# A graph layer and a slice-attention block on one core: where the diagonal's matmuls stand in TensorE's order

## The chip, the cores and the metric

One core of a Trainium2 chip (trn2) runs the whole program. The metric is the device time of one execution in microseconds. The kernel before takes 1691.5 us (median of three runs, 1691.38 to 1692.77).

## What is computed

The inputs are x (8192 x 128) and a dense matrix adj (8192 x 8192, 256 MB in float32). The first half is a graph layer, and adj, which is by far the most data, is read in it alone; the second half (slice attention with a small state-space mixer) works on the result.

```python
x = x + _L0_gnn_ref(_layernorm(x, axis=-1), adj, L0_gnn_W)
x = x + _L0_ffn_ref(_layernorm(x, axis=-1)[None], ...)[0]
# _L0_gnn_ref(x, adj, W):
A_hat = adj + jnp.eye(adj.shape[0], dtype=adj.dtype)
d_inv_sqrt = jnp.sum(A_hat, axis=1) ** (-0.5)
A_norm = d_inv_sqrt[:, None] * A_hat * d_inv_sqrt[None, :]
out = jax.nn.relu(A_norm @ (x @ W.T))
```

A column j of adj can enter the product only once row j's sum (its degree) is known, since the rows of x are scaled by it.

## The kernel before, in words

**Blocks, units and pieces.** adj is cut into 8 x 8 blocks of 1024 x 1024. A *unit* (K, h, J) is half a block: 512 rows (half h of row block K) by 1024 columns (block J), and it is loaded in two *pieces* of 256 x 1024, 1 MB each, numbered n in the order in which all engines take them. A piece lies in one of five slots of `raw`. VectorE (DVE) turns both pieces of a unit (`turn`, L1044) into one of three buffers of `turned`; TensorE (PE) then contracts the unit: eight matmuls (`matmul`, L677; the profile records each as two, so 16 records a unit) add `support(J)` times the turned unit to one of four accumulators `acc`.

**Two readings.** The degrees of row block K need all of its 8192 columns, the scaled rows `support(J)` need the degrees of J. So the first reading goes over the row blocks K = 0 to 7 and reads each whole: columns J below K are turned and contracted, the diagonal block J = K is turned, and of columns above K only the sums are taken (an "N" piece, loaded by SP's queue, L596; a turned "C" piece is loaded by POOL's queue, L1478, four DMAs each). For K = 0 and 2 (`HELD`) the two units right of the diagonal are turned too and held in `store`. The second reading, in another order, reads again and contracts what lies above the diagonal.

**From one row block to the next.** The last pieces of row block K are its two diagonal units (K,0,K) and (K,1,K). When all of its pieces are summed, DVE makes small matrices of the sums, PE's `degrees(K)` (L706 to L724) adds them up, ScalarE (ACT) takes a root (`degree_root`), and DVE scales `support(K)` (`degree_scale`, L1123, L1129) after the first two pieces of row block K+1. Only then can the diagonal be contracted (`deg_v` "scaled" in `matmul`, L674).

**Who waits for whom.** PE takes its work in the order that `plan_readings` (L125) writes down: `order.waiting` holds units that are turned but not yet placed, `contract` places the oldest. DVE may turn a unit into a buffer only when PE has contracted that buffer's unit before (`mm_done`, L1043). A slot of `raw` is loaded again when DVE and ACT are through with its piece (`piece_v`, `piece_a`; L1469 to L1472 and L591 to L593). ACT takes row sums of every piece in order (`row_sums`, L895); in between it saves the accumulators of a finished row block (`save_sums`, L926), and in row blocks 0 and 1 it copies 17 weight tiles, W0 to W16, that PE has transposed (`weight`, L682; `copy_weight`, L914: tile w is copied behind piece n = 12 + 2w). SP loads weight w behind piece n = 9 + 2w, and from w = 4 on only when PE has transposed weight w - 4 (L583, L584).

**The order at the end of a row block.** The turned buffers go round in order 0, 1, 2, but the diagonal units are kept back: they go to `carried` (L182) and are placed behind the next row block's first unit (L166 to L169):

```python
            if J < K:
                order.waiting.append(u)
                order.waiting += carried
                carried = []
            elif J == K:
                diagonal.append(u)
```

So from row block 5 to 6 PE's order is: `degrees(5)`, (5,1,4), (6,0,0), (5,0,5), (5,1,5), (6,1,0). The buffers are taken in the order (5,1,4), (5,0,5), (5,1,5), (6,0,0): unit (6,0,0) goes into the buffer of (5,1,4), unit (6,1,0) into that of (5,0,5), unit (6,0,1) into that of (5,1,5).

Of the kernel before, what the change touches and what calls it, by code (L numbers as in the profile page):

```python
# [73 lines left out]
def spread(a, b):  # L74
    marks = [((i + 0.5) / len(a), 0, v) for i, v in enumerate(a)] + [((i + 0.5) / len(b), 1, v) for i, v in enumerate(b)]
    return [v for _, _, v in sorted(marks)]
# [48 lines left out]
def plan_readings(blocks, ring):  # L125

    first, second, order = [], [], TensorOrder()
    buf_user, seq = {}, 0  # L130
    carried = []
    held_before = []
    weights = 0

    def take(u, buf):
        u.buf = buf
        u.buf_before = buf_user.get(buf)
        buf_user[buf] = u

    for K in range(blocks):  # L140
        last = K + 1 if K in HELD else K
        sums = [("N", h, r, J) for J in range(last + 1, blocks) for h in range(2) for r in range(2)]
        below = [("C", h, J) for J in range(K) for h in range(2)]
        keep = [("H", h, K + 1) for h in range(2)] if K in HELD else []
        row, diagonal, held = [], [], []
        for item in sums[:LEAD] + spread(keep + below, sums[LEAD:]) + [("C", h, K) for h in range(2)]:
            if K <= 1:

                while weights < WEIGHTS and W_FROM + 2 * weights < ring.n:
                    order.items.append(("weight", weights, K - 1))  # L150
                    weights += 1
            if item[0] == "N":
                _, h, r, J = item
                row.append((None, [ring.piece("N", K, h, r, J, None)]))
                continue
            kind, h, J = item
            u = Unit(K, h, J, J == 0, J == last, (2 * K + h) % 4)
            row.append(ring.unit(u))
            if kind == "H":
                take(u, ("held", h))  # L160
                held.append(u)
            else:
                take(u, ("turned", seq % TURNED))
                seq += 1
            order.free(u.buf_before)
# [6 lines that stand above are left out]
            while len(order.waiting) > 1:  # L172
                order.contract()
        first.append(row)
        order.degrees(K, weights)
        if held_before:

            order.waiting += held_before
            while order.waiting:
                order.contract()  # L180

        carried = diagonal  # L182
        held_before = held
    for f in range(2, 2 * blocks):
        I, h = block_of(f, blocks), f % 2
        start = I + 2 if I in HELD else I + 1
        for J in range(start, blocks):
            u = Unit(I, h, J, J == start, J == blocks - 1, (f - 2) % 3)
            i = len(second)
            second.append((f, *ring.unit(u)))  # L190
            take(u, ("turned", (i + seq) % 2))
            if i == 1:
                order.waiting += carried
            order.waiting.append(u)
            while order.waiting:
                order.contract()
    return first, second, order, diagonal[-1].m + 1
# [6 lines left out]
def block_of(f, blocks):  # L204

    order = [blocks - 1, blocks - 3, blocks - 2] + list(range(blocks - 4, -1, -1))
    return order[f // 2]


def gnn_slice_ffn(nc, x, adj, gnn_W, W_fx, b_fx, W_x, b_x, W_slice, b_slice, temperature, in_w, conv_w,  # L210
# [4 lines left out]
    TILES = N // P  # L215
    ring = Ring()
    first_plan, second_plan, pe_plan, m_first = plan_readings(NB, ring)
    pe_order, m_all = pe_plan.items, pe_plan.m
    n1 = sum(len(pieces) for row in first_plan for _, pieces in row)
# [1366 lines left out]
```

## Time and profile before

| | |
|---|---|
| median of three runs | 1691.5 us |
| the profiled execution | 1691.42 us, of it span 1689.7 us |
| PE busy / share | 1217.3 us / 72% |
| DVE busy / share | 1123.2 us / 66% |
| POOL busy / share | 915.3 us / 54% |
| ACT busy / share | 710.1 us / 42% |
| read from HBM, mean rate | 407.30 MB, 253 GB/s over the span |
| row block 0 ends (its degrees begin on PE) | 124.35 us |
| row blocks 1 to 7 end | 239.63, 368.11, 486.04, 615.07, 745.61, 877.31 and 1014.3 us |
| second reading (from the end of row block 7) | its last matmul starts at 1530.2 us |
| the rest | to 1689.7 us |

The span is the time from the first to the last instruction. Every row block has 32 pieces and so 32 MB. A row block's end is the place where PE starts the `degrees` matmuls (L715), which wait for DVE's last small matrix, which waits for all pieces. The first reading is thus a chain of eight stretches that can't overlap by more than the pieces that fit into five slots.

### The profile page before, as it was taken

How to read it: one execution, taken by the hardware profiler on the slowest of the kernel's cores; microseconds unless marked ns; L12 is line 12 of the kernel's file. 1: busy time of each engine (PE TensorE's matmuls, PEld its weight loads, DVE VectorE, ACT ScalarE, POOL GpSimd, SP SyncE). 2: the span in 40 equal slices, each digit the busy share in tenths (PEclk: the TensorE clock that was granted, in tenths of full speed). 3: DMA queues.
4: the chain of work that ended last, by engine and by line, in shares of the span. 5: the costliest groups of instructions: out<-in, count | busy, mean ns of one | idle time of the engine just before them, and what ended most of it. 6: DMA issues, size and time to landing. Idle time of an engine off the chain costs nothing. (4 is left out here: it accounts for less than half of the span.)

```text
span 1689.7 us, 13616 instructions
## 1 busy us (share of the span) xinstructions
PE 1217.3 (72%) x3106; PEld 572.7 (34%) x3106; DVE 1123.2 (66%) x1364; ACT 710.1 (42%) x3025; POOL 915.3 (54%) x1210
## 2 busy tenths in 40 slices
PE   2114232827549739749958968899999999996698
PEld 1012011313224314324323424444444444442454
DVE  5555455665864875866976993688777777675544
ACT  3443434452524553552552650154444445445111
POOL 2121233433524544645764883689999989964101
PEclk9999656958869869969979988999999999998589
DMA  8998897897986987996995995888989879958555
GB/s 304 387 334 298 301 296 227 275 302 239 332 269 190 322 265 205 311 279 186 295 290 151 292 291 165 239 258 269 278 267 271 268 242 278 282 167 180 107 119 155
DMA packets 241840, 430.26 MB, mean 255 GB/s; under 512 B 88136, under 2 KB 138440, under 8 KB 241760
## 3 DMA queue, kind: packets, MB, share of 16 engines
q0 software_dynamic: 148992, 273.76, 55.5%
q1 hardware_dynamic: 92768, 155.64, 28.4%
q8 instruction: 25, 0.41, 0.1%
q14 instruction: 55, 0.45, 0.1%
HBM read 407.30 MB, written 20.97 MB: 253 GB/s over the span
## 5 line engine op out<-in xcount | busy, mean ns | idle before, releaser
L1478 POOL DMA_DIRECT2D raw<-in_adj x1024 | 728.9, 719 | 602.4 <-DVE turned L1044 298.1
L677 PE MATMUL acc<-turned,store 128*128 128x512 f32 x1984 | 911.3, 616 | 113.4 <-DVE turned L1044 107.9
L1044 DVE STREAM_TRANSPOSE turned<-raw 128x2048 f32<-128x2048 f32 x248 | 567.1, 2296 | 258.8 <-PE acc L677 258.8
L677 PEld LDWEIGHTS acc<-turned,store 128*128 128x128 f32 x1984 | 389.8, 198 | 614.8 <-issue 571.4
L906 ACT ACTIVATE x_in<-raw 128x256 f32<-128x256 f32 x608 | 245.1, 404 | 359.9 <-DMA raw<-in_adj 269.6
L1063 DVE TENSOR_REDUCE part_c<-raw 128x3 f32<-128x768 f32 x152 | 142.6, 938 | 72.4 <-DMA raw<-in_adj 71.3
L972 ACT ACTIVATE turned<-turned,neg_mx 128x64 f32<-128x64 f32 x512 | 170.4, 337 | 35.5 <-POOL turned L1521 35.2
L1059 DVE TENSOR_REDUCE part_n<-raw 128x1 f32<-128x1024 f32 x104 | 122.5, 1203 | 57.7 <-DMA raw<-in_adj 57.6
L715 PE MATMUL bank_d<-mid,row_st 128*128 128x4 f32 x32 | 7.9, 352 | 211.9 <-DVE nat L1117 211.9
L902 ACT ACTIVATE x_in<-raw 128x1024 f32<-128x1024 f32 x104 | 109.8, 1056 | 84.9 <-DMA raw<-in_adj 80.1
L906 ACT ACTIVATION_READ_ACCUMULATOR x_in<-raw 128x1 f32 x608 | 113.4, 187 | 0.0
L972 ACT ACTIVATION_READ_ACCUMULATOR turned<-turned,neg_mx 128x1 f32 x512 | 97.5, 190 | 0.0
L1527 POOL TENSOR_TENSOR turned<-turned 128x512 f32<-128x512 f32 x64 | 82.7, 1293 | 5.0
L965 ACT ACTIVATE xnT<-bank_ab 128x128 f32<-128x128 f32 x64 | 17.7, 277 | 156.3 <-PE bank_ab L753 156.3
L1521 POOL TENSOR_TENSOR turned<-turned,rden 128x512 f32<-128x512 f32 x64 | 67.5, 1054 | 26.5 <-DVE rden L1267 16.6
L715 PEld LDWEIGHTS bank_d<-mid,row_st 128*128 128x128 f32 x32 | 7.4, 322 | 217.8 <-issue 217.8
L690 PE MATMUL bank_d<-ident,store 128*128 128x128 f32 (+2 forms) x68 | 16.8, 395 | 77.8 <-ACT late L912 64.0
L767 PE MATMUL bank_ab<-turned,store 128*128 128x512 f32 x128 | 68.4, 619 | 4.4 <-POOL turned L1521 4.4
L906 ACT ACTIVATE nat<-raw 128x256 f32<-128x256 f32 x152 | 60.8, 400 | 0.0
L880 PE MATMUL acc<-turned,nat 128*128 128x512 f32 x128 | 58.9, 605 | 0.7 <-ACT nat L1029 0.7
L983 ACT ACTIVATE nat<-bank_d,dcol 128x128 f32<-128x128 f32 x64 | 18.3, 368 | 97.7 <-PE bank_d L744 97.7
L1557 POOL DMA_DIRECT2D out_x<-turned x16 | 12.2, 760 | 70.0 <-DVE turned L1455 70.0
(215 smaller groups left out, 875.3 us busy)
## 6 DMA issues: line engine op xcount, KB each, us to landing
raw<-in_adj POOLq DMA_DIRECT2D x1024, 256.0 KB, 6.3
raw<-in_adj SPq DMA_DIRECT2D x104, 1024.0 KB, 9.5
sw_dram<-turned SPq DMA_DIRECT2D x64, 256.0 KB, 4.5
raw<-sw_dram SPq DMA_DIRECT2D x64, 256.0 KB, 7.2
store<-in_x SPq DMA_DIRECT2D x32, 128.0 KB, 7.6
x_in<-in_x SPq DMA_DIRECT2D x16, 256.0 KB, 5.8
out_x<-turned POOLq DMA_DIRECT2D x16, 256.0 KB, 3.9
store<-in_L_ffn_hy_in_w SPq DMA_DIRECT2D x9, 256.0 KB, 12.6
```

Source lines behind the costliest of these rows:

```text
L677: ins = pe.matmul(acc[b][:, :], support(u.J)[:, w, :], columns(u)[:, w, :], start=(u.first and w == 0), stop=(u.last and w == NW - 1), ski ...
L767: pe.matmul(bank_b[:, :], xn[:, q % XN, :], sw[:, q % 2, :], start=(q == 0), stop=(q == TILES - 1), skip_group_check=True).then_inc(tt_don ...
L880: ins = pe.matmul(acc[r % 4][:, :], M_sb[:, w, :], sw_t[:, r % 4, w, :], start=(w == 0), stop=(w == NW // 2 - 1))
L902: act.activation(junk_of(p, None), raw[:, p.slot, 0:BK], ACT.Copy, accum_out=part_n[:, p.K % 2, T4 * p.h + 2 * p.r, p.J:p.J + 1]).then_inc ...
L906: ins = act.activation(junk_of(p, u), raw[:, p.slot, u * WC:(u + 1) * WC], ACT.Copy, accum_out=part_c[:, p.K % 2, UP * (2 * p.h + p.r) + u ...
L972: ins = act.activation(expd[:, q % 2, h * G:(h + 1) * G], logit[:, q % 2, h * G:(h + 1) * G], ACT.Exp, scale=-1.0, bias=neg_mx[:, q % 2, h ...
L1044: dve.transpose(columns(u)[:, :, p.r * PR:(p.r + 1) * PR].rearrange("p w (u q) -> p u w q", q=Q), raw[:, p.slot, :].rearrange("p (u w q) - ...
L1059: dve.tensor_reduce(part_n[:, p.K % 2, T4 * p.h + 2 * p.r + 1, p.J:p.J + 1], raw[:, p.slot, BK:2 * BK], AX.X, ALU.add).then_inc(piece_v, 1)
L1063: dve.tensor_reduce(part_c[:, p.K % 2, at + ACT_U:at + UP, p.J:p.J + 1], raw[:, p.slot, :].rearrange("p (u c) -> p u c", c=WC)[:, ACT_U:UP ...
L1478: pool.dma_start(raw[Q * a:Q * (a + 1), p.slot, :], src).then_inc(g_in[p.slot], 16)
L1521: pool.tensor_tensor(s3, expd[:, q % 2, :].rearrange("p (h g) -> p h g", h=H), rden[:, q % 2, :].unsqueeze(2).to_broadcast([P, H, G]), ALU ...
L1527: pool.tensor_tensor(sw_sum, sw_sum, sw[:, q % 2, :], ALU.add).then_inc(sw_done.sem, 1)
```

## The change

Behind the degrees of row blocks 0 to 5 the diagonal's two units (with the held ones, where there are some) are placed at once, ahead of the next row block's first unit. For K = 6 and 7 nothing moves.

```diff
@@ -173,13 +173,14 @@
                 order.contract()
         first.append(row)
         order.degrees(K, weights)
-        if held_before:
-
-            order.waiting += held_before
+        if K < blocks - 2:
+
+            order.waiting += held_before + diagonal
             while order.waiting:
                 order.contract()
-
-        carried = diagonal
+        else:
+
+            carried = held_before + diagonal
         held_before = held
     for f in range(2, 2 * blocks):
         I, h = block_of(f, blocks), f % 2
```

No instruction is added or removed. On DVE, ACT, SP and POOL all instructions stand as before; the values that their waits for `mm_done` use follow the new order. On PE the order changes at six places.

PE from `degrees(5)` on, before. `acc2` and `acc3` behind `deg_v` are the diagonal units (5,0,5) and (5,1,5), a wait for `row_done` marks the first unit of a half of row block 6, (6,0,0) into `acc0` and (6,1,0) into `acc1`; the first unit, into `acc3`, is (5,1,4):

```order
L723 MATMUL bank_d<-nsum,ident 128x8
L677 MATMUL acc3<-turned,store 128x512 [waits piece_v,deg_v]
L677 MATMUL acc3<-turned,store 128x512 x7
L677 MATMUL acc0<-turned,store 128x512 [waits piece_v,row_done]
L677 MATMUL acc0<-turned,store 128x512 x7
L677 MATMUL acc2<-turned,store 128x512 [waits piece_v,deg_v]
L677 MATMUL acc2<-turned,store 128x512 x7
L677 MATMUL acc3<-turned,store 128x512 [waits piece_v,deg_v]
L677 MATMUL acc3<-turned,store 128x512 x7
L677 MATMUL acc1<-turned,store 128x512 [waits piece_v,row_done]
```

The same place in the changed kernel, where lines behind 182 have a number one higher:

```order
L724 MATMUL bank_d<-nsum,ident 128x8
L678 MATMUL acc3<-turned,store 128x512 [waits piece_v,deg_v]
L678 MATMUL acc3<-turned,store 128x512 x7
L678 MATMUL acc2<-turned,store 128x512 [waits piece_v,deg_v]
L678 MATMUL acc2<-turned,store 128x512 x7
L678 MATMUL acc3<-turned,store 128x512 [waits piece_v,deg_v]
L678 MATMUL acc3<-turned,store 128x512 x7
L678 MATMUL acc0<-turned,store 128x512 [waits piece_v,row_done]
L678 MATMUL acc0<-turned,store 128x512 x7
L678 MATMUL acc1<-turned,store 128x512 [waits piece_v,row_done]
```

The unit that waits for `row_done` into `acc0` has moved behind the two diagonal units; row blocks 1 to 4 end in the same way (behind 1 and 3 the two held units come first, in both kernels).

PE behind `degrees(0)`, before. L690 are the transposes of the weights W11 to W16, `acc0` and `acc1` the diagonal units (0,0,0) and (0,1,0), `acc2` is (1,0,0):

```order
L690 MATMUL bank_d<-ident,store 128x128 [waits deg_a,c_copied,w_landed2]
L690 MATMUL bank_d<-ident,store 128x128 x3
L677 MATMUL acc2<-turned,store 128x512 [waits piece_v,deg_v]
L677 MATMUL acc2<-turned,store 128x512 x7
L677 MATMUL acc0<-turned,store 128x512 [waits piece_v,deg_v]
L677 MATMUL acc0<-turned,store 128x512 x7
L690 MATMUL bank_d<-ident,store 128x128 [waits deg_a,c_copied,w_landed3]
L690 MATMUL bank_d<-ident,store 128x128 x3
L690 MATMUL bank_d<-ident,store 128x8 [waits deg_a,c_copied,w_landed0]
L690 MATMUL bank_d<-ident,store 128x8 x3
L677 MATMUL acc1<-turned,store 128x512 [waits piece_v,deg_v]
```

The same place in the changed kernel:

```order
L724 MATMUL bank_d<-nsum,ident 128x8
L678 MATMUL acc0<-turned,store 128x512 [waits piece_v,deg_v]
L678 MATMUL acc0<-turned,store 128x512 x7
L678 MATMUL acc1<-turned,store 128x512 [waits piece_v,deg_v]
L678 MATMUL acc1<-turned,store 128x512 x7
L691 MATMUL bank_d<-ident,store 128x128 [waits deg_a,c_copied,w_landed3]
L691 MATMUL bank_d<-ident,store 128x128 x3
```

Both diagonal units now stand ahead of all six transposes W11 to W16 (the rows behind), and (1,0,0) behind them; before, W11 to W14 came first, and W15 and W16 stood between the two diagonal units.

## Rows read from the trace of the kernel before

**Rows 1.** Busy time by stretch: PE, PEld, DVE, ACT, POOL, PEclk, DMA share, GB/s.
```profile
745.00:877.00 132.00, 105.73 (x238) 46.83 (x238) 101.42 (x107) 64.17 (x297) 85.36 (x122) 0.89 0.89 250
1014.00:1545.00 531.00, 511.71 (x1320) 236.35 (x1319) 371.37 (x494) 218.55 (x1136) 434.62 (x530) 0.98 0.84 247
```

**Rows 2.** Who waited for whom: total us, times, longest us.
```profile
POOL raw L1478 <- DVE turned L1044: 298.1, 67, 18.7
...
DVE turned L1044 <- PE acc L677: 258.8, 62, 21.1
```

**Rows 3.** Timeline of PE behind degrees(5): start, us, work [idle before <-releaser].
```profile
748.59 10.08 PE L677 MATMUL acc<-turned,store 128*128 128x512 f32 x16
764.23 36.13 PE L677 MATMUL acc<-turned,store 128*128 128x512 f32 x79 [5.55 <-DVE turned L1044]
```

**Rows 4.** Timeline of DVE there: first pieces of units (6,0,0), (6,1,0) and (6,0,1).
```profile
758.72 2.31 DVE L1044 STREAM_TRANSPOSE turned<-raw 128x2048 f32<-128x2048 f32 x1 [7.27 <-PE acc L677]
...
780.23 2.31 DVE L1044 STREAM_TRANSPOSE turned<-raw 128x2048 f32<-128x2048 f32 x1 [15.31 <-PE acc L677]
...
787.09 2.31 DVE L1044 STREAM_TRANSPOSE turned<-raw 128x2048 f32<-128x2048 f32 x1 [0.67 <-PE acc L677]
```

**Rows 5.** Timeline of POOL there: loads of pieces n = 199 and n = 201.
```profile
761.34 2.84 POOL L1478 DMA_DIRECT2D raw<-in_adj  x4 [8.77 <-DVE turned L1044]
782.83 2.84 POOL L1478 DMA_DIRECT2D raw<-in_adj  x4 [18.66 <-DVE turned L1044]
```

**Rows 6.** Busy time by stretch, columns as in rows 1: transfers running short, and full.
```profile
128.00:148.00 20.00, 4.19 (x16) 2.67 (x15) 10.11 (x9) 8.77 (x23) 5.66 (x8) 1.00 1.03 361
164.00:180.00 16.00, 13.48 (x38) 5.92 (x36) 5.23 (x11) 7.56 (x15) 2.70 (x4) 1.00 0.52 180
308.00:324.00 16.00, 15.03 (x36) 6.49 (x35) 11.81 (x16) 5.40 (x16) 2.88 (x4) 1.00 0.49 152
396.00:412.00 16.00, 16.00 (x39) 7.13 (x38) 8.95 (x7) 2.53 (x5) 6.99 (x10) 1.00 0.59 148
524.00:532.00 8.00, 8.00 (x20) 3.61 (x19) 4.36 (x3) 4.21 (x20) 0.00 (x0) 1.00 0.34 88
636.00:664.00 28.00, 28.00 (x64) 12.34 (x63) 13.88 (x10) 9.41 (x39) 7.69 (x11) 0.95 0.53 172
664.00:740.00 76.00, 52.16 (x111) 21.62 (x109) 62.10 (x67) 37.52 (x166) 46.44 (x67) 0.85 1.05 308
772.00:792.00 20.00, 20.00 (x48) 8.80 (x47) 11.11 (x7) 5.41 (x23) 7.97 (x12) 1.00 0.40 115
792.00:876.00 84.00, 64.89 (x149) 27.52 (x147) 77.98 (x81) 47.03 (x220) 66.29 (x94) 0.93 1.05 293
```

**Rows 7.** Timeline of PE behind degrees(2), degrees(3) and degrees(4).
```profile
386.04 29.35 PE L677 MATMUL acc<-turned,store 128*128 128x512 f32 x64 [5.55 <-DVE turned L1044]
...
513.61 34.60 PE L677 MATMUL acc<-turned,store 128*128 128x512 f32 x80 [0.69 <-ACT store L931]
...
632.40 40.19 PE L677 MATMUL acc<-turned,store 128*128 128x512 f32 x86 [5.55 <-DVE turned L1044]
```

**Rows 8.** Timeline of DVE behind degrees(1) and degrees(3): units (2,1,0) and (4,1,0).
```profile
312.15 2.31 DVE L1044 STREAM_TRANSPOSE turned<-raw 128x2048 f32<-128x2048 f32 x1 [11.07 <-PE acc L677]
...
527.64 2.31 DVE L1044 STREAM_TRANSPOSE turned<-raw 128x2048 f32<-128x2048 f32 x1 [21.09 <-PE acc L677]
```

**Rows 9.** Timeline of PE, ACT, SP in row block 1: transposed weights, their copies, a load.
```profile
127.84 1.09 PE L690 MATMUL bank_d<-ident,store 128*128 128x128 f32 x4 [0.36 <-ACT rsq L924]
...
154.03 15.57 PE L677 MATMUL acc<-turned,store 128*128 128x512 f32 x32 [17.47 <-DVE turned L1044]
...
128.97 0.60 ACT L912 ACTIVATE late<-bank_d 128x512 f32<-128x512 f32 x1 [0.23 <-PE bank_d L690]
...
170.07 0.60 ACT L912 ACTIVATE late<-bank_d 128x512 f32<-128x512 f32 x1 [14.50 <-PE bank_d L690]
...
128.96 0.34 SPq L588 DMA_DIRECT2D store<-in_L_ffn_out_w  x1
```

## The prediction

> **What bounds the kernel now.** I read the busy time by stretch first. In the second reading PE is busy for 511.7 of 531 us; it is the bound there, and the change touches nothing of it [rows 1]. In the first reading no engine is: between the degrees of row blocks 5 and 6 PE is busy for 105.7 of 132 us, DVE for 101.4, and the transfers have a share of 0.89, where a full stretch shows 1.03 to 1.05 [rows 1, 6]. So a row block is a chain of 32 transfers with holes in it. The waits say who makes holes: POOL's loads stand 298.1 us for DVE's turning, and DVE's turning stands 258.8 us for PE's contraction [rows 2]. The chain is: PE contracts late, a turned buffer stays taken, DVE can't turn, a slot of `raw` stays taken, no load is issued.
>
> At the end of row block 5 this can be followed step by step. PE contracts (5,1,4) from 748.59 to 758.67, then stands 5.55 us for unit (6,0,0) to be turned, then runs through [rows 3]. DVE turns the first piece of (6,0,0) at 758.72 and that of (6,1,0) only at 780.23, having stood 15.31 us for PE; that of (6,0,1) follows at 787.09, again on PE [rows 4]. Those two need the buffers of the diagonal units (5,0,5) and (5,1,5), which PE does after (6,0,0): 780.23 and 787.09 are just their ends. The diagonal could have been contracted from 758.67 on, as its scaled rows are ready by then (DVE's scaling lies ahead of the turning of (6,0,0)). POOL issues piece 199 at 761.34 and piece 201 at 782.83, 18.66 us late [rows 5], and from 772 to 792 the transfers have a share of 0.40. After that it is 1.05 up to the row block's end [rows 6]: nothing that was lost comes back.
>
> **The change, part by part.** No instruction is added or removed; PE's order moves, at six places. A unit costs PE 34.60 us / 80 records x 16 = 6.92 us at the higher level of its clock [rows 7]. In the new order the buffers come free in the order in which DVE takes them again: DVE may turn (6,1,0) one unit earlier and (6,0,1) one unit earlier, and PE does the diagonal while DVE turns (6,0,0). What the path gains is the transfer time that was lost, as long as the transfers are full again up to the row block's end. Lost is the stretch x (1 - share / 1.04):
>
> - Row block 1 to 2: (2,1,0) stands 11.07 us for PE, which does (2,0,0) before (1,0,1), though the latter waits only for row block 1's degrees [rows 8]. 308 to 324 us: 16 x (1 - 0.49/1.04) = **8.5 us** [rows 6]. ACT's saving of row block 1's sums also comes sooner; that is in the same stretch.
> - 2 to 3: 396 to 412 us, 16 x (1 - 0.59/1.04) = **6.9 us** [rows 6]; PE stood 5.55 us for (3,0,0) [rows 7].
> - 3 to 4: PE doesn't stand here, it runs through the held units, (4,0,0) and the diagonal [rows 7], yet (4,1,0) stands 21.09 us [rows 8]; it gets its buffer one unit, 6.92 us, sooner. Part of the hole belongs to ACT, which waits for the held units' sums, and stays. I count only 524 to 532 us: 8 x (1 - 0.34/1.04) = **5.4 us** [rows 6].
> - 4 to 5: 636 to 664 us, 28 x (1 - 0.53/1.04) = 13.7 us; 5 to 6: 772 to 792 us, 20 x (1 - 0.40/1.04) = 12.3 us [rows 6]. In these PE is behind afterwards: it gains only its 5.55 us [rows 3, 7] and the slow start behind them (36.13 us for 79 records that cost 34.17 at 34.60/80 each: 2.0 us; 40.19 for 86: 3.0 us [rows 3, 7]), so 7.5 and 8.5 us, and DVE will stand for it by a microsecond or two some more times. Of the transfers' 26.0 us I take nine tenths, **23.4 us**.
> - 6 to 7 and 7 to the second reading: nothing moves.
>
> The sixth place costs something. Behind `degrees(0)` PE now does (0,0,0) and (0,1,0) before it transposes W11. Queued behind that: ACT copies W11 at 128.97, before the row sums of piece 35; SP loads weight 15 at 128.96, as soon as W11 is transposed, and piece 41 stands behind it in its queue [rows 9]. The two units took 15.57 us where they are the first after a pause [rows 9] (that stretch holds (1,0,0) and (0,0,0), the same work). So W11 comes at about 129.3 + 15.6 = 145 instead of 127.84, and ACT stands 16 to 17 us. The loads from piece 40 on need ACT's earlier pieces. What is in flight, 38 and 39, is about 2 MB, 5.8 us at the 361 GB/s of 128 to 148 us [rows 6], so the transfers run dry at about 137 and start again at about 149.5: 12.5 us lost. In return ACT no longer stands 14.50 us for W15 behind (1,0,0) and (0,0,0) [rows 9], and the hole of 164 to 180 us goes, 16 x (1 - 0.52/1.04) = 8.0 us [rows 6]. Net **-4.5 us**; between 0 (ACT's two waits, 16.5 and 14.5, are nearly alike) and -16 (both units at the lower of the clock's two levels, 1.2 instead of 2.4 GHz: twice 13.84 us).
>
> Sum: 8.5 + 6.9 + 5.4 + 23.4 - 4.5 = 39.7 us off the profiled execution's 1691.4 us (it agrees with the median, 1691.5): **1651.7 us**. Ends: all holes full, 46.8 with no loss in row block 1, gives 1644.6 (a little less if ACT's part of the hole in row block 4 goes too); the rivals give the other end.
>
> **The rivals.**
>
> *PE takes over as the bound.* If in row blocks 3, 5 and 6 not the transfers but PE's chain decides, only PE's idle time goes: 3 x 5.55 and the slow starts of 2.0, 3.0 and 1.7 us (29.35 for 64 records [rows 7]), 23.3 us; nothing in row block 4, where PE didn't stand; row block 2's 8.5 stays, the loss of 4.5 too: 27.3 us, **1664 us**. For it: a unit costs 6.92 us on PE, and 2.1 MB at 293 GB/s [rows 6] take 7.2 us, so they are close. Against it: the transfers are the slower of the two, and PE is busy for 64.9 of 84 us there while they are full. Chance 0.11.
>
> *The weights' wait is dearer.* With both units at the lower level, the loss is 16 instead of 4.5 us: **1663 us**. For it: units behind a pause have started slowly above. Against it: the 15.57 us hold only 1.7 us of slow start (32 records at 34.60/80 are 13.84 us). Chance 0.06.
>
> *Transfers make good what they lose.* Row block 1 runs at 361 GB/s while full, row block 6 at 293 [rows 6]. If row block 6 could run at 361 too, its 84 us would shrink by 84 x (1 - 293/361) = 15.8 us, more than its hole of 12.3; then the holes would be no loss, closing them no gain, and only the loss in row block 1, which is at the high rate already, would stay: 1691.4 + 4.5 = **1696 us**, slower. It decides once the rate behind a hole rises by a sixth. Against it: behind the holes of before the share is 1.05 at 293 and 308 GB/s, with nothing left to speed up. Chance 0.04.
> The Trainium skill, page "DMA: Bandwidth & Descriptors", section "Specifications", puts the limit of one core's reads from HBM at about 358 GB/s; by that alone row block 6 would have this reserve, and the sum would be the last rival's. The row of 128 to 148 us agrees with the figure, that of 792 to 876 us doesn't: full, and a fifth below it.
>
> *The gain is given back at the ends of the row blocks*, so that the time is within 0.2% of before: 0.03. That the change does not do what it says is excluded by PE's order.
>
> **How the numbers follow.** Forecast 0.76, with its own spread of 1644 to 1657; the rivals as above. The first two are within 1668 and all others outside. Range 1641 to 1668: the low end holds the full sum with some microseconds of ACT's hole, the high end the first two rivals. A measurement can tell about 0.2%, 3.4 us, from no change. Faster by more: 0.76 + 0.11 + 0.06 = 0.93; the same 0.03; slower 0.04.
>
> **What would show it.** Right: PE's 5.55 us ahead of the first unit are gone behind degrees(2), (4) and (5); DVE's waits for PE drop from 258.8 us by 50 or more; row blocks 5 and 6 are 10 to 13 us shorter, 2 to 4 by 5 to 9, row block 7 and everything behind as long as before; row block 1 is a little longer, with one wait of ACT for W11 of 15 to 18 us in place of that for W15. Wrong: transfers still short of 1.0 early in row blocks 5 and 6, or DVE standing for PE all through them (first rival); row block 1 longer by over 8 us (second); shares full but row blocks as long as before (third).

## The result, and the profile after

The changed kernel takes 1650.7 us (median of four runs, 1648.21 to 1652.58) against 1691.4 us (four runs of the kernel before beside them): a ratio of 0.976, with a 95% interval of 0.974 to 0.978. The profiled execution took 1651.39 us, of it span 1649.7 us.

Where the 40 us came from is seen by cutting both traces at the same places, the first `degrees` matmul of each row block on PE (L715 before, L716 after). Row block 6, for instance, lasts from 717.84 to 837.35 us now, 745.61 to 877.31 before. (Row block 7 of the kernel before ends at 1013.72 us by this cut; the 1014.3 us of the table of times before is where the last of these matmuls starts.)

| us | row block 0 | 1 | 2 | 3 | 4 | 5 | 6 | 7 | the rest |
|---|---|---|---|---|---|---|---|---|---|
| before | 124.3 | 115.3 | 128.5 | 117.9 | 129.0 | 130.5 | 131.7 | 136.4 | 676.0 |
| after | 124.5 | 116.8 | 120.5 | 112.1 | 124.2 | 119.8 | 119.5 | 137.3 | 675.0 |
| gained | -0.2 | -1.5 | 8.0 | 5.8 | 4.8 | 10.7 | 12.2 | -0.9 | 1.0 |
| in the sum of the prediction | 0 | -4.5 | 8.5 | 6.9 | 5.4 | 23.4 for both | | 0 | 0 |

These are single profiled executions. A row block that an edit doesn't touch differs by up to 2.6 us between the kernels below, and what lies behind row block 7 by up to 3.6 us, so a difference of 1 us in one cell says nothing.

**The waits** (who stood for whom: total us, times, longest us), kernel after, against [rows 2]:

```profile
POOL raw L1479 <- DVE turned L1045: 234.8, 67, 15.4
...
DVE turned L1045 <- PE acc L678: 196.2, 59, 14.3
```

DVE stands 62.6 us less for PE (258.8 before), POOL 63.3 us less for DVE. The pair falls together, as it should if it is one chain: a turned buffer that comes free sooner lets DVE turn sooner, which frees a slot of `raw` sooner.

**The end of row block 5**, kernel after: timelines of PE, DVE and POOL behind `degrees(5)` (start, us, work, idle before), against [rows 3 to 5]:

```profile
720.39 0.57 PE L724 MATMUL bank_d<-nsum,ident 128*128 128x8 f32 x2
720.82 41.77 PE L678 MATMUL acc<-turned,store 128*128 128x512 f32 x91
```
```profile
730.44 2.31 DVE L1045 STREAM_TRANSPOSE turned<-raw 128x2048 f32<-128x2048 f32 x1 [6.77 <-PE acc L678]
...
737.31 2.31 DVE L1045 STREAM_TRANSPOSE turned<-raw 128x2048 f32<-128x2048 f32 x1 [0.66 <-PE acc L678]
...
744.17 2.31 DVE L1045 STREAM_TRANSPOSE turned<-raw 128x2048 f32<-128x2048 f32 x1 [0.66 <-PE acc L678]
```
```profile
733.06 2.84 POOL L1479 DMA_DIRECT2D raw<-in_adj  x4 [8.27 <-DVE turned L1045]
739.91 2.84 POOL L1479 DMA_DIRECT2D raw<-in_adj  x4 [4.02 <-DVE turned L1045]
```

PE no longer stands: one row of 91 records without the break of 5.55 us. Unit (6,0,0) is turned 12.6 us behind the start of the degrees (730.44 - 717.84), as before (758.72 - 745.61 = 13.1); but (6,1,0) follows at 19.5 instead of 34.6 us and (6,0,1) at 26.3 instead of 41.5. Each is 15 us sooner, which is about the 5.55 us of standing, 2.0 us of slow start and one unit of 6.92 us (14.5 us). POOL's wait ahead of the second load is 4.02 instead of 18.66 us.

**Busy time by stretch**, kernel after (PE, PEld, DVE, ACT, POOL, PEclk, DMA share, GB/s), against [rows 1, 6]: row blocks 5, 6 and 7, and the two ends of row block 6:

```profile
598.00:718.00 120.00, 91.03 (x207) 40.86 (x208) 93.54 (x100) 60.71 (x260) 70.11 (x99) 0.87 0.96 285
718.00:837.00 119.00, 102.17 (x238) 46.05 (x238) 101.23 (x103) 64.13 (x297) 84.60 (x121) 0.92 0.99 275
728.00:744.00 16.00, 16.00 (x39) 7.06 (x38) 12.41 (x8) 5.56 (x29) 6.70 (x10) 1.00 0.61 172
744.00:836.00 92.00, 76.17 (x177) 33.06 (x175) 83.47 (x83) 50.85 (x234) 70.40 (x100) 0.94 1.05 291
837.00:975.00 138.00, 117.83 (x272) 53.40 (x272) 108.45 (x109) 66.71 (x316) 91.50 (x130) 0.91 0.88 247
```

Row block 6's transfers have a share of 0.99 where it was 0.89, and from 744 us on they are full, at 291 GB/s as against 293 before. The hole of 772 to 792 us, share 0.40, has gone. What is left, 0.61 from 728 to 744 us, is the hole that stood ahead of it before too, while (6,0,0) waits for (5,1,4). Row block 7 keeps its share of 0.88.

**Row block 1**, kernel after: timelines of PE and ACT behind `degrees(0)`, and shares, against [rows 9]:

```profile
129.44 16.90 PE L678 MATMUL acc<-turned,store 128*128 128x512 f32 x32 [1.82 <-DVE store L1130]
146.17 0.60 PE L691 MATMUL bank_d<-ident,store 128*128 128x128 f32 x4
...
146.81 0.60 ACT L913 ACTIVATE late<-bank_d 128x512 f32<-128x512 f32 x1 [17.93 <-PE bank_d L691]
```
```profile
136.00:152.00 16.00, 12.03 (x37) 5.58 (x35) 3.17 (x2) 4.73 (x9) 2.84 (x4) 1.00 0.17 39
...
168.00:184.00 16.00, 9.48 (x16) 3.80 (x16) 11.34 (x33) 7.42 (x16) 4.47 (x7) 0.71 1.05 386
```

W11 comes behind both diagonal units, ACT stands 17.93 us for it, and the transfers nearly stop. By the prediction's rule 16 x (1 - 0.17/1.04) = 13.4 us are lost.

### The profile page after: what moved, and what is told of

It reads as the page before. It is cut to its first block and busy times, and to the rows that moved or that the text cites. A ratio compares the mean times of both kernels' runs of the same rounds, so it can differ in the third digit from the quotient of the medians.

```text
span 1649.7 us, 13616 instructions
## 1 busy us (share of the span) xinstructions
PE 1208.7 (73%) x3106; PEld 570.6 (35%) x3106; DVE 1125.1 (68%) x1364; ACT 708.5 (43%) x3025; POOL 916.4 (56%) x1210
## 5 line engine op out<-in xcount | busy, mean ns | idle before, releaser
L973 ACT ACTIVATE turned<-turned,neg_mx 128x64 f32<-128x64 f32 x512 | 170.4, 338 | 23.4 <-POOL turned L1522 23.3
L716 PE MATMUL bank_d<-mid,row_st 128*128 128x4 f32 x32 | 7.9, 352 | 216.4 <-DVE nat L1118 216.4
L716 PEld LDWEIGHTS bank_d<-mid,row_st 128*128 128x128 f32 x32 | 7.4, 321 | 222.4 <-issue 222.4
L1558 POOL DMA_DIRECT2D out_x<-turned x16 | 12.2, 760 | 71.0 <-DVE turned L1456 71.0
## 6 DMA issues: line engine op xcount, KB each, us to landing
store<-in_L_ffn_hy_in_w SPq DMA_DIRECT2D x9, 256.0 KB, 12.6
```

What stands on the lines that cost most here:

```text
L973: ins = act.activation(expd[:, q % 2, h * G:(h + 1) * G], logit[:, q % 2, h * G:(h + 1) * G], ACT.Exp, scale=-1.0, bias=neg_mx[:, q % 2, h ...
```

## The experiments

The theory: the gain is the time in which transfers stood, because turned buffers came free in another order than DVE takes them again. The rivals: PE's idle time alone is the gain (PE as the bound), or the gain comes from somewhere else than from the six places, or the loss in row block 1 is dearer than it looks. Each experiment starts from the changed kernel; times are medians, ratios are to the kernel before in the same job (1691.7 us for the first four, 1692.65 us for the last four). Lengths of row blocks are cut out of each kernel's profiled execution as above.

**Row block 0 as before, the rest changed (not_k0).**

```diff
-        if K < blocks - 2:
+        if 0 < K < blocks - 2:
```
For the other K the order is that of before (held units placed, the diagonal to `carried`).

> The change without its first place: behind the degrees of row block 0 the order is that of before, behind those of 1 to 5 that of the change. Theory (two units ahead of the weights' transposes lengthen row block 1, nothing else depends on it): row block 1 is 115.3 us again in place of 116.8, all others as in the changed kernel, so 1 to 2 us under the changed kernel's time on the same chip, about 1649 us. The prediction's own size for this term (4.5 us) would give 1646 us. Rival (the first place costs nothing, the 1.5 us are scatter): the changed kernel's time, row block 1 at 116.8 us.

Measured: 1648.5 us (1646.77 to 1650.83), ratio 0.9745 [0.973, 0.976]. Row block 1 takes 115.5 us, as before the change (115.3), against 116.8. By the row block the sixth place costs 1.3 us, by the medians 2.2 us, with overlapping intervals, and both are within the scatter. The other kernels don't make it clearer: row block 1 takes 116.1 to 116.8 us in the four with both units ahead of W11 (after, half_pe_row6, waiting_first, k6_too), and 115.3, 115.5, 115.6 and 116.7 us in the four with the order of before (before, not_k0, only_k5, best). So a loss is not shown; if there is one, it is 1 to 2 us, and the 4.5 us of the prediction are too many.

**Only row block 5 changed (only_k5).**

```diff
-        if K < blocks - 2:
+        if K == blocks - 3:
```

> The change at one place alone, behind the degrees of row block 5. Theory (the hole in the transfers of row block 6 is closed and nothing comes back later): row block 6 takes 119 to 121 us in place of 131.7, all others as before, in all 11 to 12 us under before, 1679 to 1681 us. Rival (only PE's idle time and slow start are gained): 7.5 us, 1684 us. Rival (given back): row block 7 or the second reading longer by what row block 6 is shorter, 1691 us.

Measured: 1680.29 us (1679.25 to 1681.68), ratio 0.9933 [0.9917, 0.995], 11.4 us less than the kernel before (8.5 to 14 by the interval). Row block 6 takes 119.5 us, as in the full change, and every other row block is as long as before within 1.2 us. So this place's gain doesn't hang on the other five, and it is the size of the transfers' hole (12.2 us by row block 6) and not of PE's idle time and slow start, 7.5 us.

**One diagonal unit at once, one behind the next row block's first unit (between).**

```diff
-            order.waiting += held_before + diagonal
+            order.waiting += held_before + diagonal[:1]
             while order.waiting:
                 order.contract()
+            carried = diagonal[1:]
```

> Behind the degrees of row blocks 0 to 5 only the first diagonal unit is placed at once; the second stands behind the next row block's first unit. PE has work while DVE turns that first unit, so its wait of 5.55 us there is gone just as in the changed kernel, and its order holds the same units; but the buffer of the second diagonal unit comes free one unit, about 7 us, later. Theory (what counts is when buffers come free for DVE and so slots for the transfers): in row blocks 5 and 6 DVE's third unit is turned about 7 us later than in the changed kernel and the transfers run dry for about 3 us in each; less or nothing in row blocks 2 to 4; in all 3 to 10 us over the changed kernel, 1654 to 1661 us. Rival (PE's idle time is what counts): the changed kernel's time within 2 us, 1649 to 1653 us.

Measured: 1648.05 us (1645.09 to 1651.29), ratio 0.9743 [0.972, 0.9766]. The expected time was missed: it is no slower than the full change, and the time alone would speak for the rival. Two things offset each other, of which I had foreseen one. The timeline of DVE behind `degrees(5)` (which start at 707.5 us here) shows the foreseen one:

```profile
720.43 2.31 DVE L1046 STREAM_TRANSPOSE turned<-raw 128x2048 f32<-128x2048 f32 x1 [7.11 <-PE acc L679]
...
727.30 2.31 DVE L1046 STREAM_TRANSPOSE turned<-raw 128x2048 f32<-128x2048 f32 x1 [0.66 <-PE acc L679]
...
741.03 2.31 DVE L1046 STREAM_TRANSPOSE turned<-raw 128x2048 f32<-128x2048 f32 x1 [7.53 <-PE acc L679]
```

The third unit is turned 33.5 us behind the degrees, instead of 26.3, and row block 6 takes 123.0 us, 3.5 more than in the full change. But row block 5 doesn't lose by the same edit (119.8 in both, 117.2 to 119.0 in three other kernels with the changed order; why not stays open). And row block 1 takes 110.8 us, 6.0 less, because only one unit stands ahead of W11 now. The timelines of PE and ACT there:

```profile
129.27 8.71 PE L679 MATMUL acc<-turned,store 128*128 128x512 f32 x16 [1.82 <-DVE store L1131]
...
138.45 0.60 ACT L914 ACTIVATE late<-bank_d 128x512 f32<-128x512 f32 x1 [9.75 <-PE bank_d L692]
```

ACT waits 9.75 instead of 17.93 us for W11, and 7.77 us for W15, and from 136 to 152 us the transfers keep a share of 0.69 instead of 0.17. Two units in a row ahead of a weight make one long wait, ahead of W11 (after) or of W15 (before, 14.50 us [rows 9]); one unit at each place leaves each wait short.

**Half of PE's work left out in row block 6 (half_pe_row6).**

```diff
             def matmul(u, w):
+                if u in first_units and u.K == 6 and u.J < 6 and w in (1, 2, 3, 4):
+                    return
```

> The changed kernel, but of the eight matmuls of each of the twelve units left of the diagonal in row block 6 the middle four are left out, so PE has 12 x 3.5 = 42 us less to do there, and buffers come free sooner. Theory (the transfers are the bound of row block 6, PE's lag is not): row block 6 takes 117 to 119.5 us where the changed kernel took 119.5. Rival (PE has become the bound): row block 6 is shorter by 8 us or more, under 111 us.

Measured, one run: 1646.93 us. Row block 6 takes 118.9 us against 119.5, while PE is busy for 24.7 us less. (42 us less were expected; the granted clock of the stretch was 0.79 instead of 0.92, so what was left ran slower.) The stretch in this kernel:

```profile
715.00:834.00 119.00, 77.52 (x150) 33.30 (x150) 101.83 (x104) 64.43 (x298) 84.98 (x121) 0.79 0.99 276
```

PE is busy for 77.52 us instead of 102.17, and the transfers have the same share, 0.99. So PE doesn't bound row block 6, and the first rival falls for it. One thing was not expected: row block 7 got 3.6 us shorter (133.7). Its own units are whole, but the unit (6,1,5), which PE contracts behind `degrees(6)`, takes half as long. So it is likely that this one unit stands in the way of the next row block's first buffer. This gave the next experiment.

**The waiting unit ahead of the degrees (waiting_first).**

```diff
         first.append(row)
+        while order.waiting:
+            order.contract()
         order.degrees(K, weights)
```

The unit that `plan_readings` holds back when a row block ends, such as (5,1,4), needs none of the row block's degrees. Here it is contracted ahead of them.

> The changed kernel, and in each row block the one unit that still waits is contracted ahead of the row block's degrees instead of behind them (PE stands idle there for 15 us and more, and its turned data are there). Theory (what bounds a row block's start is when DVE gets a buffer and POOL a slot): the first unit of the next row block can be turned about 8 us sooner in row blocks 2 to 7 and at the start of the second reading; the transfers' holes that are left there (in row block 6 from 728 to 744 us, share 0.61, of the changed kernel) close; 4 to 8 us at each of seven places, 1595 to 1620 us. Rival (the transfers' bytes bound the row blocks by now): 1640 us or more.

Measured: 1601.26 us (1598.84 to 1602.97), ratio 0.9463 [0.944, 0.9486]: 49 us less than the changed kernel. Row blocks 2 to 7 are shorter by 5.5, 6.2, 2.2, 6.1, 6.9 and 12.2 us, what lies behind them by 10.1. DVE turns the first unit of row block 6 5.75 us behind the degrees instead of 12.6, with no wait for PE, and the hole that the changed kernel has from 728 to 744 us is closed. The timeline of DVE at that place, the stretch where the hole was, and that of row block 6, in this kernel:

```profile
702.92 0.94 DVE L1066 TENSOR_REDUCE part_c<-raw 128x3 f32<-128x768 f32 x1
703.79 2.30 DVE L1047 STREAM_TRANSPOSE turned<-raw 128x2048 f32<-128x2048 f32 x1
```
```profile
703.00:719.00 16.00, 16.00 (x31) 6.94 (x32) 13.18 (x10) 12.05 (x54) 8.20 (x12) 0.83 1.07 295
693.00:811.00 118.00, 102.49 (x240) 46.87 (x240) 106.48 (x116) 68.68 (x312) 87.57 (x125) 0.92 1.04 289
```

The last term comes from the second reading: behind `degrees(7)` PE contracted (7,1,6) for 9.17 us in the changed kernel, then stood 4.76 us for DVE (`dall`, the reciprocals of the roots that scale the rows), and began the second reading 16.9 us behind the degrees' start. Now it begins 4.4 us behind it (940.21 - 935.79):

```profile
935.79 0.99 PE L718 MATMUL bank_d<-mid,row_st 128*128 128x4 f32 x4 [6.85 <-DVE nat L1120]
...
940.21 29.49 PE L680 MATMUL acc<-turned,store 128*128 128x512 f32 x64 [1.29 <-DVE dall L1128]
```

**The new order for row block 6's diagonal too (k6_too).**

```diff
-        if K < blocks - 2:
+        if K < blocks - 1:
```

> The changed kernel with the same order behind the degrees of row block 6 as well. Theory: row block 7, which is 137 us long with units left of the diagonal alone, is shorter by 10 to 13 us as row block 6 became by the change, 1638 to 1641 us. Rival (row block 7 is bound by PE, which has 16 units of 7 us there): under 4 us, 1647 us or more.

Measured: 1643.97 us (1642.88 to 1649.87), ratio 0.9723 [0.9696, 0.975]. The time lies between the two expectations. Row block 7 takes 133.6 us, 3.7 less than with the diagonal carried, where 10 to 13 were expected. That is the rival's size, but not its reason, as stretches of row block 7 and the timelines of DVE and PE in it show:

```profile
845.00:862.00 17.00, 10.15 (x18) 4.39 (x18) 7.73 (x8) 5.72 (x28) 5.65 (x8) 0.70 0.42 124
862.00:900.00 38.00, 38.00 (x90) 16.79 (x89) 34.66 (x23) 17.73 (x82) 29.43 (x42) 1.00 0.92 258
900.00:935.00 35.00, 35.00 (x83) 15.51 (x82) 34.89 (x47) 20.65 (x100) 28.09 (x41) 1.00 1.02 290
```
```profile
845.24 2.31 DVE L1045 STREAM_TRANSPOSE turned<-raw 128x2048 f32<-128x2048 f32 x1 [11.76 <-PE acc L678]
...
850.77 1.23 DVE L1130 TENSOR_TENSOR store<-store,dall 128x1024 f32<-128x1024 f32 x1
...
861.93 2.31 DVE L1045 STREAM_TRANSPOSE turned<-raw 128x2048 f32<-128x2048 f32 x1 [9.00 <-PE acc L678]
```
```profile
852.05 105.98 PE L678 MATMUL acc<-turned,store 128*128 128x512 f32 x240 [6.85 <-DVE store L1130]
```

The hole at the start of the row block stays: from 845 to 862 us the share is 0.42, 17 x (1 - 0.42/1.04) = 10.1 us. DVE scales the rows behind the first two pieces of the next row block. Row block 7 has only turned pieces, and its first two wait for the buffer of (6,1,5). So the scaling starts 18.0 us behind the degrees (850.77 - 832.76), where behind `degrees(5)` in the changed kernel it starts 3.7 us behind them (721.51 - 717.84), and PE stands 6.85 us for it before it can do the diagonal. From 862 to 900 us PE sets the pace (0.92, some 4 us lost), and from 900 us on the transfers are full (1.02, then 1.05).

**Both together (best),** row block 0 as before the change:

```diff
         first.append(row)
+        while order.waiting:
+            order.contract()
         order.degrees(K, weights)
-        if K < blocks - 2:
+        if 0 < K < blocks - 1:
```

> Both edits together (the waiting unit ahead of the degrees, row block 6 as well), and behind the degrees of row block 0 the order of before. Theory: the gains add but for row block 7, where both close the same hole: 1575 to 1610 us. Rival (once these holes are closed another limit stands right behind them): as the kernel with the waiting unit ahead of the degrees, within 5 us.

Measured: 1596.22 us (1595.03 to 1599.38), ratio 0.9437 [0.941, 0.9464], 5.0 us below waiting_first, inside the theory's range and at the edge of the rival's 5 us. Row block 7 gives 3.8 us (121.3 against 125.1), as much as in k6_too, so that gain adds; row block 1 takes 116.7 us in both, so the order of before behind `degrees(0)` gives nothing here.

**The first diagonal units behind W14 (best2).** As best, and in row block 1 both diagonal units of row block 0 are placed between the transposes of W14 and W15, ahead of (1,0,0), so that no weight waits for both units and (1,0,0):

```diff
+            if K == 1 and carried and weights == 15:
+                order.waiting += carried
+                carried = []
+                while order.waiting:
+                    order.contract()
             if item[0] == "N":
```

> As the kernel with both edits, and in row block 1 the diagonal units of row block 0 stand behind the transposes of W11 to W14 and ahead of (1,0,0), where PE is idle. Theory (ACT's waits for W11 or W15 dry up the transfers of row block 1): row block 1 is 107 to 112 us long, 4 to 8 us under the kernel with both edits. Rival (row block 1 is bound by its bytes): the same time within 2 us.

Measured: 1584.82 us (1584.31 to 1588.3), ratio 0.9371 [0.9348, 0.9394]. It beats best by 11.4 us, more than was expected, 10.2 of them in row block 1 (106.5 us). PE does the two units from 136.67 to 152.5 us, in the 17.47 us in which it stood before [rows 9], so that W11 comes as early as before (128.17 us) and W15 at 154.54 us, 10 us earlier than in the changed kernel (164.64). The kernel is 66 us below the changed one and the fastest of all. Its stretches of row blocks 1, 6 and 7:

```profile
124.70:231.00 106.30, 41.57 (x102) 20.64 (x102) 62.49 (x84) 46.74 (x136) 27.00 (x39) 0.75 0.93 324
684.00:796.00 112.00, 101.55 (x237) 46.03 (x238) 100.76 (x104) 64.46 (x298) 84.39 (x120) 0.94 1.05 293
796.00:918.00 122.00, 116.28 (x270) 52.68 (x270) 108.08 (x108) 66.37 (x314) 90.51 (x129) 0.94 0.99 279
```

In row block 6 no hole is left: its share over the whole 112 us is 1.05, the full one. Row blocks 5 and 6 take 112 to 114 us in waiting_first, best and best2 alike; that is about the transfers' time for 32 pieces at this rate (33.6 MB at 293 GB/s are 114.5 us).

## Why the prediction was right, and where a step missed

- **What bounds the first reading: right.** The gain lies in the row blocks whose holes close, and it is the hole's size that counts, not PE's idle time: only_k5 gains 11.4 us where PE stood 5.55, and half_pe_row6 takes a quarter of PE's busy time away and gains nothing clear of the scatter in its row block.
- **Row blocks 2 to 4: right in place, the sizes within the scatter but for row block 4's.** 8.0, 5.8 and 4.8 us for 8.5, 6.9 and 5.4. In not_k0, half_pe_row6 and k6_too, whose order is the same here, the gains are 7.6 to 10.1, 7.9 to 8.2 and only 2.7 to 3.4 us, so the term of row block 4 is too large in all four. PE's break of 5.55 us is gone behind `degrees(2)`, `degrees(4)` and `degrees(5)`: the timelines of PE in the changed kernel show one row of contractions each, up to the end of the view.

```profile
364.76 35.44 PE L678 MATMUL acc<-turned,store 128*128 128x512 f32 x75
...
601.04 49.22 PE L678 MATMUL acc<-turned,store 128*128 128x512 f32 x108
```

- **Row blocks 5 and 6: right.** 22.9 us together for 23.4, of holes worth 26.0 (24.5 in k6_too, 26.3 in not_k0). In row block 5 a part of the hole stays in the changed kernel, 28 x (1 - 0.92/1.04) = 3.2 us:

```profile
612.00:640.00 28.00, 28.00 (x67) 12.45 (x66) 21.92 (x15) 8.32 (x34) 19.20 (x28) 1.00 0.92 258
```

  By the letter one of the prediction's signs of being wrong appeared, transfers short of 1.0 early in row blocks 5 and 6 (also 0.61 from 728 to 744 us). The hole of row block 6 stood there before the change as well (0.58 from 756 to 772 us) and was not in the sum, so the sign was worded too widely to tell the rival from the forecast.
- **Row block 1: the mechanism right, the term mis-sized.** The prediction set 12.5 us of a new hole against 8.0 us of an old one. The new hole came as worked out (13.4 us; the two units took 16.90 us, not 15.57; ACT's wait 17.93 us, inside the 15 to 18). What was missed is a second hole of before, from 148 to 156 us, about where PE's wait of 17.47 us for a turned unit ends [rows 9]. PE's standing is not its cause, for best2, where PE works there, has a hole at that place too (0.51 from 152 to 160 us); DVE stood there until 150.7 us for one of POOL's loads. The stretch in the kernel before, with its share of 0.56:

```profile
148.00:156.00 8.00, 1.97 (x3) 0.97 (x4) 5.29 (x4) 4.77 (x15) 0.00 (x0) 1.00 0.56 188
```

  It is worth 8 x (1 - 0.56/1.04) = 3.7 us, and it closed as well: from 152 to 160 us the share is 1.01 after (why was not tried). With it the term is 8.0 + 3.7 - 13.4 = -1.7 us, which agrees with the -1.5 us measured. This 3 us too pessimistic term is offset by the other terms' 2.7 us too optimistic ones (8.5 + 6.9 + 5.4 + 23.4 = 44.2 against 41.5). That the sum came within 1 us of the median is luck to this extent; single terms are known to 2 us or so.
- **Row block 7 and behind: right,** 137.3 for 136.4 and 675.0 for 676.0 us.
- **The rivals.** PE as the bound falls for row block 6 by half_pe_row6 and only_k5; in row block 5, with less work on PE, the gain of 10.7 us (11.6 to 13.3 in not_k0, half_pe_row6 and k6_too) is above the 8.5 of its idle time too, and row block 4 gained 2.7 to 4.8 us where PE hadn't stood. In row block 7, where the change does nothing, PE sets the pace in one stretch of k6_too, worth some 4 us; the larger hole there is the wait for the scaled rows. The weights' wait at the lower level of the clock did not come: the two units took 16.90 us. Transfers did not make good what they lost: full, row block 6 runs at 291 GB/s after and 293 before, whether it has a hole or not. The Trainium skill, page "DMA: Bandwidth & Descriptors", section "Specifications", names some 358 GB/s as the limit of one core's reads from HBM; row block 1's stretch of 168 to 184 us moved 386 GB/s, above that, and row block 6's 291 GB/s are below it at a share of 1.05. The rate at which transfers are full is thus read from the stretch in question.
- **What the prediction didn't see** because nothing in the change touches it: holes worth more than those that it closes. The unit waiting behind the degrees cost 49 us, which waiting_first takes back, and the weights behind the diagonal 10 to 11 us, which best2 does. The wait was in its own rows: (6,0,0) stood 7.27 us for (5,1,4) [rows 4].

## What to carry to other kernels

Where buffers go round in a fixed order, give them back in that order: one unit placed out of turn held up two loads here, which cost 3 to 14 us a row block, while its engine was 80% busy or less. Price such a hole as its length times (1 - share / full share), with the full share and rate of the same stretch, look for every hole that the edit can close and not only the largest, and check that the transfers are full again afterwards, for else the gain is given back. And at each point where all engines wait for one result, look for work queued behind it that doesn't need it (the waiting unit, 49 us) and for small work queued behind large (the weights, 10 us). Before an order is carried to the next place, see that its premise holds there: behind `degrees(6)` the scaled rows were not ready, and the same order gave 3.7 us instead of 10 to 13.

## What the runs showed of the hardware

- Full transfers have no one rate. A row block of pieces that POOL's queue loads (four DMAs of 256 KB, 1 KB at a stretch in HBM) is full at 291 to 293 GB/s; row block 1, mostly pieces that SP's queue loads (one DMA of 1 MB, 4 KB at a stretch), at 361 GB/s before [rows 6] and 386 in the stretch above, at about the same share of busy time. Whether the size of the stretch or the queue does it was not tried.
- PE's granted clock is low behind `degrees(1)` to `degrees(7)`, a mean of 0.59 to 0.73 of full speed over the first 11 to 13 us, so mostly the lower of its two levels. It was 0.61 from 718 to 728 us in the changed kernel, behind 22.12 us in which PE stood, and 0.60 from 745 to 757 us before, behind 20.40 us. Behind `degrees(0)`, where PE had stood 8.46 us, it was 1.00 from 128 to 140 us. What differs between the kernels is what follows: PE that goes on without a break is at 1.00 from 728 to 744 us; before, with its break of 5.55 us, it was at 0.79 from 756 to 772 us. Behind `degrees(2)` it is 1.00 from 373 to 381 us without the break, and 0.66 from 380 to 388 us with it.
